# Attention scores on 64 rows of the array, the row maximum's group in the other half

**Profiler page.** How to read it: one execution, slowest core, us unless ns; L and a number is a source line. 1 busy time by engine, 2 the same in 40 slices (tenths; PEclk the granted TensorE clock), 3 DMA queues, 4 the chain that set the end, 5 groups by cost and what they waited for, 6 DMA issues and landing times.

```text
span 335.3 us, 14761 instructions
## 1 busy us (share of the span) xinstructions
PE 275.3 (82%) x6274; PEld 188.3 (56%) x6274; DVE 256.5 (76%) x683; ACT 219.0 (65%) x457; POOL 102.1 (30%) x220
## 2 busy tenths in 40 slices
PE   3228899889989989999997778999999789977432
PEld 1103368456656648697665456696866466744221
DVE  5228988989878897787887897887789986563673
ACT  3013389768777876776784956777666866795453
POOL 6837826005531843172332000271310000100100
PEclk9999999999999999999997999999999999999655
DMA  4624895700542283025204300034300000000000
GB/s 136 156 89 148 163 288 154 136 4 2 154 89 53 93 193 103 6 97 98 83 21 130 63 2 4 19 114 82 100 5 3 3 2 20 4 2 3 2 16 16
DMA packets 20374, 23.96 MB, mean 71 GB/s; under 512 B 2358, under 2 KB 17622, under 8 KB 19542
## 3 DMA queue, kind: packets, MB, share of 16 engines
q1 hardware_dynamic: 19484, 22.31, 25.7%
q10 hardware_dynamic: 826, 0.72, 0.8%
HBM read 13.44 MB, written 9.37 MB: 68 GB/s over the span
## 4 chain that ended last, share of the span: by engine, by line
PE 50%; DVE 23%; DMA 8%; issue 7%; ACT 6%; POOL 4%; ACTq 1%; SPq 0%; DVEq 0%; POOLq 0%
PE st L873 17%; PE pv L927 12%; PE sm L873 10%; PE side L873 9%; DVE row_max L704 7%; DVE masked L707 4%; DMA qst<-q_scratch 3%; DMA q_scratch<-q_parts 2%; DMA qst<-max_rows 2%; PE side L1016 2%; DVE y L835 1%; ACT probs L579 1%; DVE bn L725 1%; ACT o_raw L586 1%; DVE y L842 1%
## 5 line engine op out<-in xcount | busy, mean ns | idle before, releaser
L579 ACT ACTIVATE probs<-st 128x512 f32<-128x512 f32 x256 | 149.0, 595 | 53.0 <-PE st L873 51.0
L873 PE MATMUL sm<-kst,qst 128*32 128x512 bf16 x1024 | 111.7, 390 | 23.9 <-DMA qst<-q_scratch 12.4
L873 PE MATMUL st<-qst,kst 128*32 128x256 bf16 x2048 | 112.0, 274 | 2.1 <-DMA qst<-max_rows 1.6
L704 DVE TENSOR_REDUCE row_max<-sm 128x1 f32<-128x512 f32 x128 | 82.6, 685 | 26.0 <-PE sm L873 24.5
L707 DVE CUSTOM_DVE_ANT_0 masked<-sm,mask_max 128x512 bf16<-128x512 f32 x128 | 85.9, 686 | 21.6 <-PE sm L873 20.5
L873 PEld LDWEIGHTS st<-qst,kst 128*32 128x32 bf16 x2048 | 72.1, 97 | 31.3 <-DMA qst<-max_rows 2.1
L927 PE MATMUL pv<-probs,vst 128*32 128x256 f32 x1024 | 83.3, 384 | 2.5 <-ACT o_raw L586 2.1
L873 PEld LDWEIGHTS sm<-kst,qst 128*32 128x32 bf16 x1024 | 35.4, 97 | 41.7 <-DVE row_max L704 14.6
L873 PE MATMUL st<-mask_exp,id 128*32 128x512 bf16 x512 | 57.3, 379 | 0.4 <-ACT probs L579 0.4
L927 PEld LDWEIGHTS pv<-probs,vst 128*32 128x32 f32 x1024 | 34.7, 110 | 13.1 <-ACT o_raw L586 6.1
L546 POOL CAST max_parts<-row_max 128x8 bf16<-128x8 f32 x32 | 6.5, 202 | 107.8 <-DVE row_max L707 82.8
(11 more groups left out here) (121 smaller groups left out, 341.0 us busy)
## 6 DMA issues: line engine op xcount, KB each, us to landing
kst<-k_scratch SPq DMA_DIRECT2D x14, 384.0 KB, 5.9
k_scratch<-k_parts SPq DMA_DIRECT2D x7, 384.0 KB, 2.6
qst<-q_scratch SPq DMA_DIRECT2D x14, 192.0 KB, 7.0
k_scratch<-k_parts SPq DMA_DIRECT2D x7, 256.0 KB, 2.9
q_scratch<-q_parts SPq DMA_DIRECT2D x7, 192.0 KB
k_scratch<-k_parts SPq DMA_DIRECT2D x10, 128.0 KB, 2.9
q_scratch<-q_parts SPq DMA_DIRECT2D x7, 128.0 KB
ctx_sb<-ctxT SPq DMA_DIRECT2D x2, 256.0 KB, 3.0
```

The lines of the kernel that those rows point to most:

```text
L579: nc.scalar.activation(probs[step % NP][:, 2 * odd:2 * odd + 2, :], st[half % NST][:, :, :], ACT.Exp, scale=SCALES[layer]).then_inc(exp_do ...
L704: nc.vector.tensor_reduce(m_out, sm[count % 2][:, :], X, ALU.max).then_inc(max_taken, 1)
L873: ins = nc.tensor.matmul(out[c:c + 32], lhsT[:, c:c + 32], rhs, start=start, stop=stop)
```

**Old kernel.**

| | before |
|---|---|
| time, median of 3 | 337.93 us |
| profiled execution, time | 337.89 us |
| profiled execution, span | 335.3 us |
| TensorE matmul busy | 275.3 us (82%) |
| TensorE weight load busy | 188.3 us (56%) |
| VectorE busy | 256.5 us (76%) |
| ScalarE busy | 219.0 us (65%) |
| GpSimd busy | 102.1 us (30%) |
| share of the chain that ended last | TensorE 50%, VectorE 23%, DMA 8%, ScalarE 6% |
| mean granted TensorE clock | 0.96 of full speed |

**Computes.**

```python
energy = jnp.einsum('nqhd,nkhd->nhqk', q, k)                 # layer 0
attn = jax.nn.softmax(energy / jnp.sqrt(jnp.float32(D)), axis=3)
out = jnp.einsum('nhql,nlhd->nqhd', attn, v).reshape(N, Lq, D)
...
scores = jnp.einsum('bhqd,bhkd->bhqk', Q, K) / np.sqrt(D_K)  # layer 1
scores = jnp.where(mask == 0, -jnp.inf, scores)
attn = jax.nn.softmax(scores, axis=-1)
out = jnp.einsum('bhqk,bhkd->bhqd', attn, V)
...
h = bit_linear(x, w1)                                        # feed-forward
h = depthwise_conv1d(h.transpose(0, 2, 1), conv_w, conv_b)
h = jax.nn.silu(h.transpose(0, 2, 1))
return bit_linear(h, w2)
```

**Patch.** The scores of a head contract only over its own 64 partitions (50 rows for `st`, 48 for `sm`). The heads are laid out anew: of each unit of four heads, two lie in the lower half and two in the upper half, so the query tile needs only 8 head places and no zeros. A half-step's `st` uses one half of the rows and its `sm` the other, and the `sm` group is issued between the two heads of `st`. The mask is also added on 64 rows, of identity and mask; since each half of the partitions holds half of the keys, a second copy of the mask with its halves exchanged is made once by two DMAs. The row maxima of a unit go to the query tile by two DMAs (before: one). The clearing of the query tiles is gone, as is the zero-filling DMA before each later block.

```diff
-CLEARS = 5
+CLEARS = 3
+PARTS = 6 * DH
+ROWS = PARTS + 2
...
+def max_tile(m):
+    return m // HG, 2 * (1 - m % 2) + m // 2 % 2
...
+    add(18, "swap_mask", 0, 0)
...
-        qst = [sb(f"qst{i}", [128, H, S], bf16) for i in range(SLOTS)]
+        qst = [sb(f"qst{i}", [128, H // 2, S], bf16) for i in range(SLOTS)]
...
-        mask_exp = sb("mask_exp", [128, KT, 1, S], bf16)
+        mask_exp = sb("mask_exp", [128, 2, KT, 1, S], bf16)
...
+                    elif kind == "swap_mask":
+                        sp.wait_ge(mask_set, 2)
+                        for upper in range(2):
+                            sp.dma_start(mask_exp[64 * upper:64 * upper + 64, 1, :, 0, :],
+                                         mask_exp[64 - 64 * upper:128 - 64 * upper, 0, :, 0, :]).then_inc(mask_swapped, 16)
...
-                            sp.wait_ge(zeros16_set, 1)
-                            for upper in range(2):
-                                row = 64 * upper + 6 * DH
-                                sp.dma_start(qst[k % SLOTS][row:row + 2, 8 * upper:8 * upper + 8, :], zeros16[:, :]).then_inc(kq_read[k], 16)
...
-                        row = 64 * (HG * j // 8) + 6 * DH
-                        sp.dma_start(qst[k // NJ % SLOTS][row:row + 2, HG * j:HG * j + HG, :],
-                                     max_rows[k % 2][:, :]).then_inc(max_placed[k % 2], 16)
+                        for upper in range(2):
+                            sp.dma_start(qst[k // NJ % SLOTS][64 * upper + PARTS:64 * upper + ROWS, 2 * j:2 * j + 2, :],
+                                         max_rows[k % 2][HG * upper:HG * upper + HG, :]).then_inc(max_placed[k % 2], 16)
...
-            nc.gpsimd.memset(qst[0][:, :, :].rearrange("p h c -> p (h c)").bitcast(f32), 0.0).then_inc(slot_set[0], 1)
-            nc.gpsimd.memset(zeros16[:, :], 0.0).then_inc(zeros16_set, 1)
...
-            def scores_t(n):
+            def scores_t(n, g):
...
-                if kt == 0 and not odd:
-                    pe.wait_ge(max_placed[u % 2], 16 * (u // 2 + 1))
-                if n >= NST:
-                    pe.wait_ge(exp_done, n - NST + 1)
-                if layer == 1:
-                    if n == 2 * PER_BLOCK * AT_BLOCK[(1, 0)]:
-                        pe.wait_ge(mask_set, 2)
-                    grouped(st[n % NST][:, :, :], id16[:, :], mask_exp[:, kt, :, :].broadcast_to([128, 2, S]), start=True, stop=False)
-                for g in range(2):
-                    h = HG * j + 2 * odd + g
-                    ins = grouped(st[n % NST][:, g, :], ks[:, h % 8, 128 * kt:128 * kt + 128], qs[:, h, :],
-                                  start=layer == 0, stop=layer == 0 or g == 1)
-                ins.then_inc(st_filled, 1)
+                u, rows = step // KT, slice(64 * odd, 64 * odd + ROWS)
+                if g == 0:
+                    if kt == 0 and not odd:
+                        pe.wait_ge(max_placed[u % 2], 32 * (u // 2 + 1))
+                    if n >= NST:
+                        pe.wait_ge(exp_done, n - NST + 1)
+                    if layer == 1:
+                        if n == 2 * PER_BLOCK * AT_BLOCK[(1, 0)]:
+                            pe.wait_ge(mask_set, 2)
+                            pe.wait_ge(mask_swapped, 32)
+                        half_rows = slice(64 * odd, 64 * odd + 64)
+                        for c in range(4):
+                            col = 64 * odd + 32 * (c % 2)
+                            nc.tensor.matmul(st[n % NST][32 * c:32 * c + 32, :, :], id16[half_rows, col:col + 32],
+                                             mask_exp[half_rows, int(c // 2 != odd), kt, :, :].broadcast_to([64, 2, S]),
+                                             start=True, stop=False)
+                ins = grouped(st[n % NST][:, g, :], kst[k % SLOTS][rows, 2 * j + g, 128 * kt:128 * kt + 128],
+                              qst[k % SLOTS][rows, 2 * j + g, :], start=layer == 0, stop=layer == 0 or g == 1)
+                if g == 1:
+                    ins.then_inc(st_filled, 1)
...
-                h = HG * j + g
-                grouped(sm[count % 2][:, :], qst[k % SLOTS][:, h, 128 * t:128 * t + 128],
-                        kst[k % SLOTS][:, h % 8, :], start=True, stop=True).then_inc(sm_filled, 1)
+                t, g = max_tile(m)
+                rows = slice(64 * (g // 2), 64 * (g // 2) + PARTS)
+                grouped(sm[count % 2][:, :], qst[k % SLOTS][rows, 2 * j + g % 2, 128 * t:128 * t + 128],
+                        kst[k % SLOTS][rows, 2 * j + g % 2, :], start=True, stop=True).then_inc(sm_filled, 1)
...
             for half in range(FIRST, LAST + 1):
-                if 0 <= half + 2 < 2 * STEPS:
-                    scores_t(half + 2)
-                count = half + LEAD
+                n, count = half + 2, half + LEAD
+                if 0 <= n < 2 * STEPS:
+                    scores_t(n, 0)
                 if 0 <= count < 8 * UNITS:
                     scores(count // 8, count % 8)
+                if 0 <= n < 2 * STEPS:
+                    scores_t(n, 1)
...
-    by_dim = np.arange(D).reshape(H, DH).T.reshape(-1)
+    places = [HG * (i // 2) + 2 * upper + i % 2 for upper in range(2) for i in range(H // 2)]
+    by_dim = np.arange(D).reshape(H, DH)[places].T.reshape(-1)
```

More of the change, by code:

```diff
@@ L35 @@
 PER_BLOCK = NJ * KT
-KQ_READ = [192 if k < EXPANDED else 64 if k < SLOTS else 96 for k in range(NB)]
-SLOT_SET = (2, CLEARS - 1, CLEARS - 1)
+KQ_READ = [192 if k < EXPANDED else 64 for k in range(NB)]
+SLOT_SET = (1, CLEARS - 1, CLEARS - 1)
 WO = HG * (DH + 1)
@@ L50, in add @@
         at.setdefault(round(2 * step), []).append(task)
-    for piece in range(4):
+    for piece in range(2):
         add(-24, "clear", 1, piece)
-    add(-20.5, "clear", 0, 4)
-    add(-13, "clear", 1, 4)
-    for piece, step in enumerate((-7.5, -6.5, -5, -4, -3)):
+    add(-20.5, "clear", 0, 2)
+    add(-13, "clear", 1, 2)
+    for piece, step in enumerate((-7.5, -6.5, -5)):
         add(step, "clear", 2, piece)
@@ L202, in build @@
         first_row = sb("first_row", [128, 128])
-        zeros16 = sb("zeros16", [H, S], bf16)
         neghalf = sb("neghalf", [128, QT])
@@ L224, in build @@
         row_max = [sb(f"row_max{i}", [128, QT, HG]) for i in range(2)]
-        max_parts = [sb(f"max_parts{i}", [128, QT, 2, HG], bf16) for i in range(2)]
+        max_parts = [sb(f"max_parts{i}", [128, QT, 2, 2, 2], bf16) for i in range(2)]
         max_rows = [sb(f"max_rows{i}", [2 * HG, S], bf16) for i in range(2)]
@@ L285, in build @@
         stored = sem("stored")
-        id_set, ones_set, zeros16_set, hid_set = (
-            sem(n) for n in ("id_set", "ones_set", "zeros16_set", "hid_set"))
+        id_set, ones_set, hid_set = (sem(n) for n in ("id_set", "ones_set", "hid_set"))
         slot_set = [sem(f"slot_set{i}") for i in range(SLOTS)]
@@ L310, in build @@
         ffn0_added, bo_added = sem("ffn0_added"), sem("bo_added")
-        mask_set = sem("mask_set")
+        mask_set, mask_swapped = sem("mask_set"), sem("mask_swapped")
         w_summed, w_mean_set, w_quant = sem("w_summed"), sem("w_mean_set"), sem("w_quant")
@@ L341, in move_q @@
         def move_q(eng, k):
-            eng.wait_ge(slot_set[k], SLOT_SET[k])
             for part in range(3):
@@ L354, in move_q @@
                     of_heads = q_scratch[k, part].rearrange("(d h) c -> d h c", d=DH)[:, heads, :]
-                    eng.dma_start(qst[k][row:row + DH * n, heads, :],
+                    eng.dma_start(qst[k][row:row + DH * n, :, :],
                                   of_heads.unsqueeze(0).broadcast_to([n, DH, 8, S])).then_inc(kq_read[k], 16)
@@ L443, in _ @@
                             sp.wait_ge(st_filled, 2 * PER_BLOCK * (old + 1))
-                            sp.wait_ge(zeros16_set, 1)
-                            for upper in range(2):
-                                row = 64 * upper + 6 * DH
-                                sp.dma_start(qst[k % SLOTS][row:row + 2, 8 * upper:8 * upper + 8, :], zeros16[:, :]).then_inc(kq_read[k], 16)
-                        else:
-                            sp.wait_ge(slot_set[k], SLOT_SET[k])
                         sp.wait_ge(q_written, 48 * (NTH[("write_q", k, 0)] + 1))
@@ L452, in _ @@
                             heads = slice(8 * upper, 8 * upper + 8)
-                            sp.dma_start(qst[k % SLOTS][64 * upper:64 * upper + 48, heads, :],
+                            sp.dma_start(qst[k % SLOTS][64 * upper:64 * upper + PARTS, :, :],
                                          q_scratch[k].rearrange("p (d h) c -> (p d) h c", d=DH)[:, heads, :]).then_inc(kq_read[k], 16)
@@ L506, in clear @@
                     clear_v(slot)
-                elif piece < 2:
+                else:
                     flat = kst[slot][:, :, :].rearrange("p h c -> p (h c)").bitcast(f32)
                     nc.gpsimd.memset(flat[:, 1024 * piece:1024 * piece + 1024], MINUS_ONES).then_inc(slot_set[slot], 1)
-                else:
```

(37 more changed lines are left out.)

**Outcome.** Slower: a run takes 3.3% more time than it did.

The changed kernel took 349.22 us (median of 4 runs, 348.45 to 353.76) against 338.47 us before (336.58 to 339.03), a ratio of 1.0326 with a 95% interval of 1.0279 to 1.0374. The slowest of the four, 353.76 us, fell in the slower state that some executions of any kernel show, and the ratio leaves it out. The forecast was 324 us, and the measured time lies outside its range. The profiled execution took 348.70 us; its span is 346.6 us.

The account below looks back on a forecast made before the run. TensorE was taken as the bound where the change acts most, VectorE as the next limit. Gains of 11, 2 (25 to 125 us) and 2 us (250 to 300 us) sum to 15, less 1, giving 324 us, range 313 to 335.

Parts of the forecast that it names:

- TensorE is the limit from 125 to 175 and from 200 to 250 us: In those two stretches TensorE was read as busy 48.86 and 48.28 of 50 us, VectorE 40.04 and 39.89.
- a group of four costs 0.22 us: Mask, st pair and sm each take about 0.22 us of the array; a half-step some 0.65 or 0.87 us.
- The two halves of the array work at once: Row maxima on the other 64 rows run behind the scores: 0.22 us less per half-step, of 0.65 or 0.87.
- The strongest way to the other side: Row halves do not overlap, TensorE saves nothing, the new wait delays ScalarE: about 341 us; chance of slower 0.11.
- The saving is a net one: The 0.22 us per half-step was counted in full, with no cost for changing between 64-row and 128-row matmuls.
- VectorE becomes the limit: In each TensorE-bound stretch, VectorE's 40 us of work at 0.90 busy takes 44.4 us: about 5.6 us back, 11 together.
- The start gives nothing: No gain was counted for the kernel's start; the cleared query tile was held to be off the path.
- One microsecond off: 1 us taken off the gain, since the second half of st waits for VectorE and the maxima need two transfers.

**Why the prediction was wrong.**

**The main cause of the measured outcome is TensorE's clock.** After the change it ran at 1.2 GHz up to 54.9 us, where the kernel before had 2.4 GHz from 28.9 us on, and it fell back five more times before the last chain of small jobs (75.4, 188.0, 201.7, 276.8 and 310.9 us) where the kernel before fell once (179.1). A group of row-maximum (`sm`) matmuls took 0.61 us at 31.6 us, where the kernel before had 0.40 from 29.2 us on. With 128 rows given back to the first 22 row-maximum groups alone, which changed neither their number nor their size otherwise, the clock was up at 28.3 us and the kernel took 342.88 instead of 349.22 us: 6.3 of the 10.8 us, or 5.3 of 11.0 by the ratios to the runs of the kernel before made alongside. (It also has 16 row switches less, 1.8 us of TensorE at the most.)

The second cause kept the overlap from making up for this: each change between 64-row and 128-row matmuls costs 0.11 us. The changed kernel has 364 such changes, by estimate 40 us of TensorE, against some 55 us that the overlap takes off (256 half-steps of 0.215 us).

In all profiled executions the long rise of the clock went with the rows of those first groups: at 128 rows it was up at 28.2 to 28.9 us (four kernels), at 48 rows at 54.7 to 68.9 us (five kernels, two of them with unused matmuls added at the start). The forecast held TensorE's clock constant without saying so.

The Trainium skill, TensorE: Matmul & The Clock Gate, Part 1, says that the throttled state is the default and that activity releases it. The trace agrees that both kernels start at the lower level (their first sm groups, at 22.8 and 23.1 us, run at half speed), but a high busy share alone did not release the clock here. Before it rose at 28.9 us the kernel before ran sm and side matmuls on 128 rows almost without a pause; the kernel after ran the same list with sm on 48 rows, two groups at once where their halves differ, was 0.89 busy from 30 to 38 us, and stayed at half clock. Fewer rows, and TensorE's time shortened by the overlap, both point the same way there. Two kernels that differ in rows alone separate them: 96 unused matmuls of 512 columns each, issued without a pause or a row switch while TensorE waited for the first transfers, took 5.70 us on 128 rows, with the clock up from 11.1 to 21.3 us, and 10.43 us on 48 rows, all of it at half speed, and there the clock was not up before 56.6 us. So 48-row matmuls left the clock low with TensorE busy throughout, without overlap of the halves and without switches. These are single profiled executions, and the rise at 11.1 us may be owed to the 128-row projections before it. Whether switches hold the clock down as well is open: where 48-row and 128-row groups alternated at the start, TensorE was busy 8.00 of 8.00 us from 30 to 38 us and the clock low until 58.9 us, yet with the `st` matmuls alone on 50 rows, four switches in every step, it stayed up.

Step by step:

- *TensorE is the limit from 125 to 175 and from 200 to 250 us, and a group of four costs 0.22 us.* This held.
- *The two halves of the array work at once, so sm hides behind st, 0.22 us less per half-step.* This held as a gross figure: a half-step with mask takes 0.43 us of TensorE from its mask to its last head, before 0.65. The strongest way to the other side that was named, no overlap between the halves, did not happen; the kernel became slower in another way.
- *The saving is a net one.* This failed; the forecast put the change of rows at nothing. Each change between 64-row scores and 128-row work costs 0.11 us. Between numbers 80 and 144 of ScalarE's 256 exponentials (one per half-step), at full clock in both kernels, 64 half-steps should save 64 x 0.215 = 13.8 us; 85 switches take 85 x 0.11 = 9.4 us back; 4.4 us are left, and TensorE's busy time fell by 4.0 us. With the st matmuls alone put on 50 rows in the kernel before, the clock was unchanged and the time rose from 337.10 to 371.94 us; its 512 switches cost TensorE 56 us.
- *VectorE becomes the limit, at 0.90 busy, which gives back 5.6 us in each of the two stretches.* This failed, as these two lines show (the same work, exponentials 80 to 144, first before, then after; from:to, length, busy us of TensorE, weight load, VectorE, ScalarE and GpSimd, then granted clock, DMA share, GB/s):

```profile
111.80:175.60 63.80, 61.47 (x1481) 45.30 (x1477) 52.42 (x142) 48.04 (x103) 26.79 (x58) 1.00 0.35 91
```

```profile
120.30:183.10 62.80, 57.49 (x1480) 24.82 (x1472) 51.66 (x143) 46.43 (x103) 26.78 (x59) 1.00 0.38 92
```

VectorE is 0.82 busy in both. Nor is 0.90 its ceiling: from 30 to 38 us the kernel before had it busy for 8.00 of 8.00 us. The stretch became 1.0 us shorter, of 4.0 us that TensorE was relieved of. The waits of the kernel after in the same stretch (who waited for whom: us, times, longest) say where the rest is:

```profile
ACT probs L579 <- PE st L874: 15.7, 28, 1.5
...
PEld st L874 <- ACT probs L579: 4.9, 12, 0.4
...
PEld st L901 <- ACT probs L579: 4.5, 11, 0.4
```

ScalarE waits for TensorE 15.7 us (12.3 before), and TensorE's weight loads for st now wait for ScalarE to empty a buffer, 4.9 and 4.5 us, a wait that the same view of the kernel before does not list. Three `st` buffers and the fixed order tie the two together. That this order is what keeps the remaining 3 us was not tried by itself.

- *The start gives nothing.* It lost 6.7 us by exponential 16, nearly all through the clock: with 128 rows given back to the first row-maximum groups, number 16 started at 52.0 us, in the kernel before at 51.7, in the changed kernel at 58.4.
- *One microsecond off for the new wait inside st and the second transfer of the maxima.* TensorE's matmuls waited for the transfers of the maxima 1.1 us in all, before 1.6, so the second transfer shows no cost; what the wait inside st costs was not isolated.

What stays open: of the 5.1 us that the kernel with a 128-row start is above the kernel before, 3.8 us come between exponentials 32 and 48, where its clock was at half speed from 72.7 to 82.9 us. No run took these later falls away. They do not come with either part alone: with only sm on 48 rows, or only st on 50, in the old layout, the clock fell once between 70 and 310 us, while all five kernels with the whole change fell five times or more after their first long rise, before the last chain. What they have beyond the parts is both groups on fewer rows and their overlap; which of the two counts stays open. Issuing the pv groups of two steps together, 64 switches less, brought the changed kernel to 346.61 us, a gain whose interval overlaps that of no gain.

**What to carry to other kernels.**

Rows left idle in a matmul are not free to take away: before cutting a contraction from 128 to 64 rows, count how often the order goes between full-row and half-row work, at 0.11 us for each crossing here, and set that against what the overlap saves. Cutting one kind of group and leaving its neighbours on 128 rows cost most: 35 us here with the transposed scores and 47 us with the row maxima, the latter at a lower clock as well. And ask what the first matmuls after a long wait do to the clock: full rows there, even if they do no more useful work, had it up 26.6 us sooner than 48 rows.

**What the runs showed of the hardware that was not expected.**

- A switch between matmuls on 128 rows and on 64 or fewer costs 0.10 to 0.11 us in either direction (from pv to the next scores 0.329 us where it was 0.216, from st to pv 0.219 us where it was 0.109), and as much at each of the four places in a step where st alone has 50 rows.
- TensorE can stay at 1.2 GHz for some 30 us while it is 0.94 busy (28.13 of 29.90 us, from 25.0 to 54.9 us), with its row-maximum matmuls on 48 rows. In another kernel 96 matmuls on 48 rows in a row, 10.43 us without a pause, did not raise it either. The busy row alone doesn't tell whether the clock will rise.
- The granted clock in the profile reads 1.00 before its first record. In the kernel before, the slices up to 28.9 us show 9, but a single sm matmul there took 0.61 to 0.63 us and from 29.2 us on 0.39: the clock was low. The durations of equal matmuls are the surer witness. The turn in the timeline of the kernel before:

```profile
27.77 1.04 PE L873 MATMUL sm<-kst,qst 128*32 128x512 bf16 x8
28.60 0.74 PE L873 MATMUL side<-x_t,proj 128*32 128x256 f32 x8
29.19 0.40 PE L873 MATMUL sm<-kst,qst 128*32 128x512 bf16 x4
```
